# Key rows formed on PE and messages formed on GpSimd in the first graph attention

## Chip, cores and metric

The kernel runs on one core of a Trainium2 chip. The time is device microseconds (us) of one execution of the whole program, which is four graph layers with a mixer and a feed-forward part each. The change touches the first graph layer alone.

## What is computed

The reference's first graph layer is an attention over edges. With `xn` the normalised rows of 3125 nodes and 50000 edges `src -> dst`, sorted by `dst`, per head h of 8 heads of 32 numbers:

```
q, k, v = xn @ Wq + bq, xn @ Wk + bk, xn @ Wv + bv
score[e, h] = sum over 32 of k[dst[e], h] * q[src[e], h] / sqrt(32)
alpha[e, h] = softmax of score over the edges with the same dst
out[n, h]   = sum over edges e with dst[e] = n of alpha[e, h] * v[src[e], h]
```

(In the kernel the gathered row of an edge's `src` holds a scaled query half and a value half, 512 numbers, and the row of its `dst` holds the key, 256 numbers.)

## The kernel before

The nodes lie in 25 tiles of 125. The edges, sorted by destination, lie in 124 groups of 512, each padded so that all its edges end in one node tile; a group is 4 columns of 128 edges. `first_graph_tables` (L1834) makes the rows: `rows_stage` runs once for query and value (stored to the DRAM table `g0_table`) and once for the keys (`g0k`, stored to the DRAM table `g0_keys`), 25 tiles each. `attention_edge_stage` (L1583) then goes through the groups. Every engine has its own program written out by hand: a prologue, a loop whose body holds 8 turns, and an epilogue, all made by `skewed` (L161). In turn n an engine serves several groups at once, each at another step, so that the steps of one group lie in successive turns:

- GpSimd, group n+3: 4 indirect DMAs gather the query and value rows of `src` (`got`, L1666) and 4 gather the key rows of `dst` (`keyed`, L1668). They wait for `added`, which VectorE (DVE) gives after the sum of group n-1 or later groups.
- DVE, group n+3: `place` (L1769), the one-hot matrix of the edge's node in its tile. Group n+2: `prod` = keys times queries (L1779), two small one-hot digits (L1782), the sums over 32 that give `score` (L1786). Group n+1: the running maximum, four halving steps over `spaced` (L1794), a reduction (L1796), `new` (L1800), `drop` (L1803). Group n: the sum of messages goes from PSUM to `acc` (L1810). Group n+1 again: `shifted` (L1814), the rescaling of `acc` (L1820), the relation one-hot (L1823), and the message = value times weight (L1827).
- TensorE (PE), in this order: transposes of `place` for group n+3 (L1718), transpose of `score` for group n+2 (L1723), the maximum carried from nodes back to edges for group n+1 (`M` below, L1731, it waits for `maxed`), 8 matmuls `spread` for group n+2 into 4 PSUM banks used in turn (L1741), and the sum of the messages of group n+1 (`pa`, 4 matmuls, L1747).
- ScalarE (ACT): evacuates `placet` (L1682), makes `expanded` (L1688), the two exponentials (L1694, L1696) and the 8 copies of the `spread` banks to `spaced` (L1705).

Each f32 matmul shows in the profile as two passes, so 4 of them are 8 instructions. Within an engine nothing overtakes; a semaphore wait holds all that is behind it. An instruction of group n+2 in turn n is that group's next step in turn n+1, one place further. So the order of the lines within a turn, and the waits between the engines, set the time of a turn, and 124 turns make the stage.

Of the kernel before, what the change touches and what calls it, by code (L numbers as in the profile page):

```python
# [1582 lines left out]
def attention_edge_stage(nc, R, name, table, keys, masks_in, acc):  # L1583
# [13 lines left out]
    with ExitStack() as ctx:  # L1597
        def sem(n):
            return nc.alloc_semaphore(f"{name}_{n}")

        def sb(n, shape, dt=F32):
# [5 lines left out]
        place = sb("place", [128, DEPTH, GT, P])  # L1607
        keyed = sb("keyed", [128, DEPTH, GT, D])
        placet = sb("placet", [P, DEPTH, GT, 128])
# [13 lines left out]
        shifted = sb("shifted", [128, 2, GT, H0])  # L1623
        spread = ctx.enter_context(nc.psum_tensor(f"{name}_spread", [P, 4, 512], F32))
        pt = ctx.enter_context(nc.psum_tensor(f"{name}_pt", [128, 512], F32))
# [6 lines left out]
                 "have_expanded", "spread_out", "copied", "maxed", "max_spread", "shifted", "exped", "messaged", "summed",  # L1632
                 "added", "masks_in", "dropped", "falls")
        (ordered, placed, turned, evacuated, scored, scores_turned, have_expanded, spread_out,
         copied, maxed, max_spread, have_shifted, exped, messaged, summed, added, masks_loaded,
         dropped, falls) = (sem(n) for n in names)
        block = ctx.enter_context(nc.Block())
# [17 lines left out]
        @block.gpsimd  # L1655
        def _(pool):
            def turn(n, k):
                g, s, sl = n + 3, (k + 3) % DEPTH, (k + 3) % LONG
# [12 lines left out]
            skewed(pool, NG, turn)  # L1671

        @block.scalar
        def _(act):
# [3 lines left out]
            def turn(n, k):  # L1678
# [21 lines left out]
                if there(g):  # L1700

                    for u in range(2 * GT):
                        j, h = u // 2, (u % 2) * 4
                        act.wait_ge(spread_out, g * (2 * GT) + (u + 1))
                        act.activation(spaced[:, j, h:h + 4, :], spread[:, u % 4, :].rearrange("p (h e) -> p h e", e=128),  # L1705
                                       ACT.Copy).then_inc(copied, 1)
# [46 lines left out]
        def _(dve):  # L1753
# [10 lines left out]
            def turn(n, k):  # L1764
# [41 lines left out]
                if there(n):  # L1806
# [4 lines left out]
                    dve.drain().then_inc(added, 1)  # L1811
                if there(g):
                    dve.wait_ge(max_spread, g + 1)
                    dve.tensor_tensor(shifted[:, s % 2, :, :], score[:, s, :, 0:H0],  # L1814
# [19 lines left out]
def first_graph_tables(nc, R, a):  # L1834

    table = nc.dram_tensor("g0_table", (N, 2 * D), F32).ap()
    keys = nc.dram_tensor("g0_keys", (N + 1, D), F32).ap()
    with ExitStack() as ctx:
        zero = ctx.enter_context(nc.sbuf_tensor("g0_zero", [1, D], F32))
# [20 lines left out]
        rows_stage(nc, R, "g0k", wsb[:, :, 2 * D:3 * D], D, finish_k,  # L1860
                   loads=[(wsb[:, :, 2 * D:3 * D], chunks_of(a["L0_gnn_Wk"], D)),
                          (bsb[:, 2 * D:3 * D], row_of(a["L0_gnn_bk"], P)), (keys[N:N + 1, :], zero[:, :])],
                   store=lambda t: keys[ds(t * P, P), :])
    return table, keys


def first_graph_layer(nc, R, a, table, keys):

# [3 lines left out]
    with ExitStack() as ctx:  # L1872
# [1467 lines left out]
def program(nc, a, out):  # L3340
    with ExitStack() as ctx:
# [17 lines left out]
        with nc.cleanup_on_exit():
# [75 lines left out]
```

## Time and profile before

| what | us |
|---|---|
| median of 3 runs (lowest to highest) | 7557.32 (7522.72 to 7576.34) |
| the profiled execution | 7546.87 |
| its span, first to last instruction | 7544.8 |
| first attention's edge stage in it, 943.5 to 2516.4 from the first to the last `new` | 1572.9 |

The profile holds one execution. Times are from its span's start. PE is matmul, PEld the weight load that overlaps it, POOL is GpSimd, SP is SyncE. A group of instructions shows its busy time, the mean of one, and the idle time of its engine just before it with what ended it ("issue": nothing that the profile shows). PEclk is the granted TensorE clock as a share of 2.4 GHz.

### The profile page before, as it was taken

To read this page: it belongs to the slowest core of one execution; us is meant where nothing else is said; L and a number is where in the kernel's file an instruction comes from. 1 tells how busy PE (TensorE), PEld (TensorE's weight loads), DVE (VectorE), ACT (ScalarE), POOL (GpSimd) and SP (SyncE) were. 2 spreads that over 40 slices of the span, in tenths; PEclk is the share of its full clock that TensorE was granted. 3 is DMA by queue.
4 is the path that set the end of the run, shared out by engine and by line. 5 is a ranking of instruction groups with operands and counts; after the bars stand their busy time and mean duration, and the time that the engine had idled before them with its cause. 6 is when DMAs were issued, how large, how long until landed. Compare 5 with 4: busy or idle time off the path is not lost. (4 is left out here: it accounts for less than half of the span.)

```text
span 7544.8 us, 68755 instructions
## 1 busy us (share of the span) xinstructions
PE 4270.5 (57%) x17043; PEld 3056.4 (41%) x17043; DVE 3441.7 (46%) x8398; ACT 1926.9 (26%) x5018; POOL 3706.2 (49%) x3581
## 2 busy tenths in 40 slices
PE   0023566666666488276665671555448964776428
PEld 0001344444444367135544561343237852544315
DVE  6700467677777611535554115643361115443461
ACT  0000155555655222003343110000012211443201
POOL 0776167677767155206665452666204433665300
PEclk9995777777767699698877795777669987898759
DMA  0001134444444166233335222333405542333500
GB/s 37 3 13 26 53 117 127 118 127 129 128 121 126 41 191 188 63 142 88 88 89 71 83 84 68 92 91 92 52 14 180 190 131 76 89 90 80 54 20 17
DMA packets 390973, 677.40 MB, mean 90 GB/s; under 512 B 127989, under 2 KB 257180, under 8 KB 387124
## 3 DMA queue, kind: packets, MB, share of 16 engines
q0 software_dynamic: 188992, 431.92, 22.8%
q1 hardware_dynamic: 201638, 241.74, 9.7%
q8 instruction: 114, 1.87, 0.1%
q14 instruction: 229, 1.88, 0.1%
HBM read 591.29 MB, written 81.90 MB: 89 GB/s over the span
## 5 line engine op out<-in xcount | busy, mean ns | idle before, releaser
L1666 POOL DMA_INDIRECT g0e_got<-g_table,g0e_rc x496 | 590.3, 1190 | 463.3 <-DMA g0e_rc<-rec_dst 183.8
L1425 POOL DMA_INDIRECT g1e_got<-g_table,g1e_rc x496 | 475.1, 958 | 552.7 <-DMA g1e_rc<-rec_dst 294.4
L1425 POOL DMA_INDIRECT g3e_got<-g_table,g3e_rc x496 | 489.3, 987 | 369.3 <-issue 131.4
L1425 POOL DMA_INDIRECT g2e_got<-g_table,g2e_rc x496 | 475.3, 958 | 347.9 <-issue 140.1
L1668 POOL DMA_INDIRECT g0e_keyed<-g_keys,g0e_rc x496 | 552.4, 1114 | 159.8 <-issue 156.1
L1492 PE MATMUL g2e_pa<-g2e_got,g2e_placew 128*125 128x256 f32 x992 | 339.3, 505 | 382.0 <-DVEq L1578 259.4
L257 POOL DMA_INDIRECT rec_dst<-bydst_rc,bydst_sloti x391 | 402.4, 1029 | 296.7 <-DVEq L449 175.5
L1705 ACT ACTIVATE g0e_spaced<-g0e_spread 125x512 bf16<-125x512 f32 x992 | 513.3, 618 | 93.6 <-PE g0e_spread L1741 56.1
L2611 PE MATMUL f_p<-f_w2s,f_hid 128*128 128x256 f32 (+1 forms) x2176 | 500.0, 387 | 36.9 <-ACT f_hid L2631 25.5
L2600 PE MATMUL f_p<-f_xt,f_w1s 128*128 128x256 f32 (+1 forms) x2176 | 494.7, 385 | 26.3 <-issue 17.3
L1741 PE MATMUL g0e_spread<-g0e_expanded,g0e_by_tile 128*125 128x512 bf16 x992 | 455.6, 618 | 94.2 <-issue 47.3
L2631 ACT ACTIVATE f_hid<-f_p,f_b1s 128x256 f32<-128x256 f32 (+1 forms) x544 | 247.8, 471 | 865.1 <-PE f_p L2600 542.8
L2600 PEld LDWEIGHTS f_p<-f_xt,f_w1s 128*128 128x128 f32 x2176 | 420.3, 194 | 88.4 <-issue 21.0
L2611 PEld LDWEIGHTS f_p<-f_w2s,f_hid 128*128 128x128 f32 (+1 forms) x2176 | 410.0, 192 | 113.0 <-ACT f_hid L2631 53.1
L257 POOL DMA_INDIRECT rec_src<-bysrc_rc,bysrc_sloti x391 | 379.9, 972 | 119.2 <-issue 119.2
L1492 PEld LDWEIGHTS g2e_pa<-g2e_got,g2e_placew 128*125 128x125 f32 x992 | 240.1, 253 | 466.6 <-issue 421.0
L1731 PE MATMUL g0e_pt<-g0e_new,g0e_placet 125*128 125x8 f32 x992 | 186.0, 316 | 418.3 <-DVEq L1801 344.8
L2566 POOL DMA_INDIRECT f_got<-f_rows,f_of_slot x176 | 185.7, 1055 | 409.5 <-PE f_pt L2588 287.2
L515 PE MATMUL ln_pt<-identf,XN 125*128 125x125 f32 x200 | 44.2, 365 | 582.3 <-DVE XN L493 510.8
L1794 DVE TENSOR_TENSOR g0e_spaced<-g0e_spaced 125x2048 bf16<-125x2048 bf16 x496 | 326.8, 659 | 90.2 <-issue 31.2
L1731 PEld LDWEIGHTS g0e_pt<-g0e_new,g0e_placet 125*128 125x128 f32 x992 | 174.9, 265 | 445.8 <-issue 367.9
L1747 PE MATMUL g0e_pa<-g0e_msg,g0e_place 128*125 128x272 f32 x992 | 328.4, 487 | 2.2 <-DVEq L1829 2.2
(652 smaller groups left out, 8537.0 us busy)
## 6 DMA issues: line engine op xcount, KB each, us to landing
f_w1s<-in_L_ffn_W SPq DMA_DIRECT2D x32, 1024.0 KB
f_w2s<-in_L_ffn_W SPq DMA_DIRECT2D x32, 1024.0 KB
g_table<-g1t_out SPq DMA_DIRECT2D x25, 1000.0 KB
f_w1s<-in_L_ffn_w SPq DMA_DIRECT2D x40, 512.0 KB
f_w2s<-in_L_ffn_w SPq DMA_DIRECT2D x40, 512.0 KB
f_results<-f_y SPq DMA_DIRECT2D x72, 256.0 KB
f_b2s<-in_L_ffn_b SPq DMA_DIRECT2D x80, 128.0 KB
f_rows<-XN SPq DMA_DIRECT2D x3, 3125.0 KB
```

Source lines behind the costliest of these rows:

```text
L257: pool.indirect_dma_start(self.rec, bass.IndirectOffsetOnAxis(self.sloti[:, c:c + 1], 0), self.rc[:, c, :], None).then_inc(scattered, 16)
L1425: pool.indirect_dma_start(got[:, g % GOTS, j, :], None, table, bass.IndirectOffsetOnAxis(rc[:, g * GT + j, idx:idx + 1], 0))\
L1492: last = pe.matmul(pa[x % adds][:, 0:width], placew[:, g % 3, j, :], got[:, g % GOTS, j, 0:width], start=(j % each == 0), stop=(j % each = ...
L1666: pool.indirect_dma_start(got[:, s, j, :], None, table, bass.IndirectOffsetOnAxis(rc[:, sl, j, R_IDX:R_IDX + 1], 0)).then_inc(got_in[s], 16)
L1668: pool.indirect_dma_start(keyed[:, s, j, :], None, keys, bass.IndirectOffsetOnAxis(rc[:, sl, j, R_KEY:R_KEY + 1], 0)).then_inc(got_in[s], 16)
L1705: act.activation(spaced[:, j, h:h + 4, :], spread[:, u % 4, :].rearrange("p (h e) -> p h e", e=128), ACT.Copy).then_inc(copied, 1)
L1731: last = pe.matmul(pm[:, j * H0:(j + 1) * H0], placet[:, s, j, :], new[:, s % 2, :], start=True, stop=True)
L1741: pe.matmul(spread[:, u % 4, :], by_tile[:, j, :], expanded[:, s % 2, h:h + 4, :], start=True, stop=True).then_inc(spread_out, 1)
L1747: last = pe.matmul(pa[:, 0:W], place[:, s, j, :], msg[:, s % 2, j, :], start=(j == 0), stop=(j == GT - 1))
L1794: dve.tensor_tensor(a, a, b, ALU.max)
L2600: last = pe.matmul(p1[n % 4][:, 0:TS], w1s[:, weights_of(s), c, f * 128:(f + 1) * 128], xt[:, s % 2, c, :], start=(c == 0), stop=(c == KC ...
L2611: last = pe.matmul(p2[n % 2][:, 0:D], hid[:, f, j * RP:(j + 1) * RP], w2s[:, weights_of(s), f, :], start=(f == 0), stop=(f == NF - 1))
```

## The change

The `g0k` stage no longer stores the key rows to DRAM. DVE writes them over the resident normalised rows (`R.XN`), which nothing reads again before they are made anew. In the edge stage the 4 key gathers, their buffer `keyed` and the DRAM table go. Instead PE forms the 512 key rows of a group from the node tile: 4 f32 matmuls `kq` of `placet` (the transposed one-hot, 125 x 128) by the tile's 125 x 256 keys, whose place is read from `tile_dst` into a register. DVE's `prod` reads them from PSUM in two halves. `kq` takes 2 PSUM banks, so `spread` has 3 banks and not 4. The message multiplication goes from DVE to GpSimd, where it stands behind the gathers of the turn. The relation one-hot is moved ahead of the wait for `max_spread`.

```diff
-        keyed = sb("keyed", [128, DEPTH, GT, D])
...
-        spread = ctx.enter_context(nc.psum_tensor(f"{name}_spread", [P, 4, 512], F32))
+        spread = ctx.enter_context(nc.psum_tensor(f"{name}_spread", [P, 3, 512], F32))
+        kq = ctx.enter_context(nc.psum_tensor(f"{name}_kq", [128, GT, D], F32))
...
+            def message(g, k):
+                s = k % DEPTH
+                pool.wait_ge(exped, g + 1)
+                parts = msg[:, s % 2, :, 0:Z].rearrange("p j (h e) -> p j h e", e=DZ)
+                pool.tensor_tensor(parts[:, :, :, 0:DH], got[:, s, :, D:2 * D].rearrange("p j (h e) -> p j h e", e=DH),
+                                   parts[:, :, :, DH:DZ].broadcast_to([128, GT, H0, DH]), ALU.mult)
+                pool.drain().then_inc(messaged, 1)
+
             def turn(n, k):
+                gather(n, k)
+                if there(n + 1):
+                    message(n + 1, k + 1)
...
-                    pool.indirect_dma_start(keyed[:, s, j, :], None, keys,
-                                            bass.IndirectOffsetOnAxis(rc[:, sl, j, R_KEY:R_KEY + 1], 0)).then_inc(got_in[s], 16)
...
-                        pe.wait_ge(copied, g * (2 * GT) + (u + 1))
-                        pe.matmul(spread[:, u % 4, :], by_tile[:, j, :], expanded[:, s % 2, h:h + 4, :], start=True,
+                        pe.wait_ge(copied, g * (2 * GT) + (u + 2 if u >= 2 else u + 3))
+                        pe.matmul(spread[:, u % 3, :], by_tile[:, j, :], expanded[:, s % 2, h:h + 4, :], start=True,
                                   stop=True).then_inc(spread_out, 1)
+                g, s = n + 3, (k + 3) % DEPTH
+                if there(g):
+                    pe.reg_load(tile_reg, R.tile_dst[0:1, ds(g, 1)])
+                    tile = pe.snap(tile_reg, min_val=0, max_val=NT - 1)
+                    pe.wait_ge(evacuated, g + 2)
+                    if not isinstance(g, int) or g > 0:
+                        pe.wait_ge(scored, g)
+                    for j in range(GT):
+                        last = pe.matmul(kq[:, j, :], placet[:, s, j, :], keys[:, ds(tile * D, D)], start=True, stop=True)
+                        if j % 2:
+                            last.then_inc(keyed, 1)
                 g, s = n + 1, (k + 1) % DEPTH
                 if there(g):
                     pe.wait_ge(messaged, g + 1)
...
-                    dve.wait_ge(got_in[s], landed(g, s, 2 * GT))
-                    dve.tensor_tensor(prod[:, :, :], keyed[:, s, :, :], got[:, s, :, 0:D], ALU.mult)
+                    dve.wait_ge(got_in[s], landed(g, s, GT))
+                    for j in range(0, GT, 2):
+                        dve.wait_ge(keyed, g * 2 + (j // 2 + 1))
+                        dve.tensor_tensor(prod[:, j:j + 2, :], kq[:, j:j + 2, :], got[:, s, j:j + 2, 0:D], ALU.mult)
...
-                    dve.wait_ge(exped, g + 1)
-                    parts = msg[:, s % 2, :, 0:Z].rearrange("p j (h e) -> p j h e", e=DZ)
-                    dve.tensor_tensor(parts[:, :, :, 0:DH], got[:, s, :, D:2 * D].rearrange("p j (h e) -> p j h e", e=DH),
-                                      parts[:, :, :, DH:DZ].broadcast_to([128, GT, H0, DH]), ALU.mult)
-                    dve.drain().then_inc(messaged, 1)
+                    dve.drain()
...
         def finish_k(dve, t, ps, out):
-            dve.tensor_tensor(out, ps[:, 0:D], bsb[:, 2 * D:3 * D], ALU.add)
+            dve.tensor_tensor(node_tile(R.XN, t), ps[:, 0:D], bsb[:, 2 * D:3 * D], ALU.add)
...
-                   store=lambda t: keys[ds(t * P, P), :])
-    return table, keys
```

On PE, in one turn of the loop, the rows before from the last `spread` on (each number at a row's end is the count of matmuls):

```order
L1741 MATMUL g0e_spread<-g0e_expanded,g0e_by_tile 125x512
L1747 MATMUL g0e_pa<-g0e_msg,g0e_place 125x272 x4
L1718 MATMUL g0e_pt<-identf,g0e_place 125x128 x4
L1723 MATMUL g0e_ps<-identf,g0e_score 128x128
L1729 REGISTER_ALU
L1731 MATMUL g0e_pt<-g0e_new,g0e_placet 128x8 x4
```

and the same place now:

```order
L1754 MATMUL g0e_spread<-g0e_expanded,g0e_by_tile 125x512
L1758 ISA
L1758 TENSOR_LOAD tile_dst
L1764 ISA
L1764 MATMUL g0e_kq<-XN,g0e_placet 128x256 x4
L1771 MATMUL g0e_pa<-g0e_msg,g0e_place 125x272 x4
L1731 MATMUL g0e_pt<-identf,g0e_place 125x128 x4
L1736 MATMUL g0e_ps<-identf,g0e_score 128x128
```

A register load and the 4 `kq` matmuls of group n+3 now stand between the `spread` matmuls of group n+2 and `pa` of group n+1.

On DVE, one turn of the loop before, from the rescaling of `acc` to the first step of the maximum:

```order
L1820 TENSOR_TENSOR g_acc<-g_acc,g0e_alpha 125x264
L1823 TENSOR_TENSOR g0e_msg<-iota,g0e_rc 128x4x8
L1827 TENSOR_TENSOR g0e_msg<-g0e_got,g0e_msg 128x4x8x32
L1769 TENSOR_TENSOR g0e_place<-iota,g0e_rc 128x500
L1773 ISA
L1773 TENSOR_LOAD tile_dst
L1779 TENSOR_TENSOR g0e_prod<-g0e_keyed,g0e_got 128x1024
L1782 TENSOR_TENSOR g0e_score<-iota,g0e_rc 128x4x12 x2
L1786 TENSOR_REDUCE g0e_score<-g0e_prod 128x4x8
L1791 ISA
L1794 TENSOR_TENSOR g0e_spaced<-g0e_spaced 125x2048
```

and now:

```order
L1849 TENSOR_TENSOR g_acc<-g_acc,g0e_alpha 125x264
L1793 TENSOR_TENSOR g0e_place<-iota,g0e_rc 128x500
L1797 ISA
L1797 TENSOR_LOAD tile_dst
L1804 ISA
L1805 TENSOR_TENSOR g0e_prod<-g0e_kq,g0e_got 128x512
L1804 REGISTER_ALU
L1805 TENSOR_TENSOR g0e_prod<-g0e_kq,g0e_got 128x512
L1808 TENSOR_TENSOR g0e_score<-iota,g0e_rc 128x4x12 x2
L1812 TENSOR_REDUCE g0e_score<-g0e_prod 128x4x8
L1817 ISA
L1820 TENSOR_TENSOR g0e_spaced<-g0e_spaced 125x2048
```

The message is gone from between the rescaling and `place`; `prod` is two halves, each behind a wait for `kq`, and the maximum of the group before (group n+1, when `prod` is of n+2) still stands behind `prod`.

## Rows read from the trace of the kernel before

**Rows 1.** Windows: the edge stage from first to last `new`, then one turn.
```profile
core 0: us, PE busy (x) PEld busy (x) DVE busy (x) ACT busy (x) POOL busy (x), PEclk, DMA share, GB/s
943.50:2516.40 1572.90, 1006.05 (x3558) 663.74 (x3558) 1130.73 (x2208) 904.42 (x2335) 1120.30 (x969) 0.73 0.42 123
2207.93:2219.35 11.42, 7.27 (x29) 4.83 (x29) 9.26 (x18) 7.47 (x19) 9.08 (x8) 0.84 0.44 133
```

**Rows 2.** Timeline of DVE over that turn: start us, us, engine, line, operation [idle before].
```profile
2210.63 1.21 DVE L1827 TENSOR_TENSOR g0e_msg<-g0e_got,g0e_msg 128x1024 f32<-128x1024 f32 x1
2211.96 0.68 DVE L1769 TENSOR_TENSOR g0e_place<-iota,g0e_rc 128x500 f32<-128x500 f32 x1
2212.85 1.23 DVE L1779 TENSOR_TENSOR g0e_prod<-g0e_keyed,g0e_got 128x1024 f32<-128x1024 f32 x1 [0.21 <-issue]
...
2215.82 2.87 DVE L1794 TENSOR_TENSOR g0e_spaced<-g0e_spaced 125x2048 bf16<-125x2048 bf16 x4 [0.21 <-issue]
```

**Rows 3.** Timeline of PE over that turn.
```profile
2208.26 1.42 PE L1731 MATMUL g0e_pt<-g0e_new,g0e_placet 125*128 125x8 f32 x8 [4.02 <-DVEq L1801]
2209.53 3.41 PE L1741 MATMUL g0e_spread<-g0e_expanded,g0e_by_tile 128*125 128x512 bf16 x8
2212.78 2.00 PE L1747 MATMUL g0e_pa<-g0e_msg,g0e_place 128*125 128x272 f32 x8
...
2215.70 0.33 PE L1723 MATMUL g0e_ps<-identf,g0e_score 128*128 128x128 f32 x1 [0.49 <-DVEq L1787]
2219.68 1.87 PE L1731 MATMUL g0e_pt<-g0e_new,g0e_placet 125*128 125x8 f32 x8 [3.65 <-DVEq L1801]
```

**Rows 4.** Timeline of ACT over that turn.
```profile
2209.97 0.26 ACT L1696 ACTIVATE g0e_msg<-g0e_shifted 128x32 f32<-128x32 f32 x1 [1.31 <-DVEq L1816]
2210.39 2.56 ACT L1705 ACTIVATE g0e_spaced<-g0e_spread 125x512 bf16<-125x512 f32 x5 [0.17 <-PE g0e_spread L1741]
...
2216.48 2.17 ACT L1688 ACTIVATE g0e_expanded<-g0e_ps,g0e_masks 128x128 bf16<-128x128 f32 x8
```

**Rows 5.** Lines by form, PE, edge stage (943 to 2517).
```profile
L1741 PE MATMUL g0e_spread<-g0e_expanded,g0e_by_tile 128*125 128x512 bf16 x984 | 452.1, 618 | 91.9 <-issue 45.0 <-ACT g0e_spaced L1705 32.9 <-ACTq L1689 12.3
L1747 PE MATMUL g0e_pa<-g0e_msg,g0e_place 128*125 128x272 f32 x984 | 324.4, 486 | 0.0
```

**Rows 6.** Timeline of PE, `pa` of another turn.
```profile
1040.89 3.83 PE L1747 MATMUL g0e_pa<-g0e_msg,g0e_place 128*125 128x272 f32 x8
```

**Rows 7.** Source of a register load on PE in another stage; ns min/median/max.
```profile
L1479 PEldq TENSOR_LOAD <-tile_dst x124: 295/301/493, 3375.1 to 4113.6; - x124
```

**Rows 8.** Tile `g0qv_ps`: a DVE sum of 512 numbers read from PSUM; ns min/median/max.
```profile
L1847 DVE TENSOR_TENSOR g0qv_out<-g0qv_ps,g_b x25: 691/692/693, 525.6 to 760.7; 125x512 f32<-125x512 f32 x25
```

**Rows 9.** Lines by form, POOL, edge stage (930 to 2510).
```profile
L1666 POOL DMA_INDIRECT g0e_got<-g_table,g0e_rc x490 | 584.6, 1193 | 278.0 <-DVEq L1811 142.9 <-issue 135.1
L1668 POOL DMA_INDIRECT g0e_keyed<-g_keys,g0e_rc x490 | 546.8, 1116 | 158.0 <-issue 154.3 <-DVEq L1811 3.7
```

**Rows 10.** Timeline of POOL over that turn, a short gather and the longest.
```profile
2208.89 0.95 POOL L1668 DMA_INDIRECT g0e_keyed<-g_keys,g0e_rc  x1 [0.30 <-issue]
...
2212.97 1.93 POOL L1666 DMA_INDIRECT g0e_got<-g_table,g0e_rc  x1 [0.30 <-issue]
```

**Rows 11.** Lines by form, POOL, whole span: arithmetic-like instructions, ns mean.
```profile
L317 POOL IOTA sort_gid<- 128x496 f32 x1 | 0.5, 549 | 28.1 <-POOLq L3345 28.1
...
L205 POOL TENSOR_SCALAR_AFFINE_SELECT identf<-identf 128x128 f32<-128x128 f32 x1 | 0.3, 286 | 0.0
```

**Rows 12.** Tile `g0k_out`: what DVE waited for before it (us, times).
```profile
  PE g0k_ps L592: 19.4, 8
  DMA g_keys<-g0k_out: 11.2, 17
```

**Rows 13.** Timeline, end of the key stage.
```profile
802.51 0.42 DVE L1858 TENSOR_TENSOR g0k_out<-g0k_ps,g_b 125x256 f32<-125x256 f32 x1 [0.65 <-DMA g_keys<-g0k_out]
807.10 0.40 SPq L552 DMA_DIRECT2D m_w<-in_L_mix_W_qkv  x1
```

More of the change, by code:

```diff
@@ L1632, in attention_edge_stage @@
                  "have_expanded", "spread_out", "copied", "maxed", "max_spread", "shifted", "exped", "messaged", "summed",
-                 "added", "masks_in", "dropped", "falls")
+                 "added", "masks_in", "dropped", "falls", "keyed")
         (ordered, placed, turned, evacuated, scored, scores_turned, have_expanded, spread_out,
          copied, maxed, max_spread, have_shifted, exped, messaged, summed, added, masks_loaded,
-         dropped, falls) = (sem(n) for n in names)
+         dropped, falls, keyed) = (sem(n) for n in names)
         block = ctx.enter_context(nc.Block())
@@ L1656, in _, with gather @@
         def _(pool):
+            def message(g, k):
[5 more added lines that the diff above has]
+                pool.drain().then_inc(messaged, 1)
             def turn(n, k):
+                gather(n, k)
+                if there(n + 1):
+                    message(n + 1, k + 1)
+            def gather(n, k):
                 g, s, sl = n + 3, (k + 3) % DEPTH, (k + 3) % LONG
@@ L1704, in turn @@
                         act.wait_ge(spread_out, g * (2 * GT) + (u + 1))
-                        act.activation(spaced[:, j, h:h + 4, :], spread[:, u % 4, :].rearrange("p (h e) -> p h e", e=128),
+                        act.activation(spaced[:, j, h:h + 4, :], spread[:, u % 3, :].rearrange("p (h e) -> p h e", e=128),
                                        ACT.Copy).then_inc(copied, 1)
@@ L1711, in _ @@
         def _(pe):
+            tile_reg = pe.alloc_register(f"{name}_pe_tile")
             def turn(n, k):
@@ L1812, in turn @@
                 if there(g):
+                    rels = [128, GT, 8]
+                    dve.tensor_tensor(msg[:, s % 2, :, Z:W], R.iota[:, 0:8].rearrange("p (a e) -> p a e", a=1).broadcast_to(rels),
+                                      rcf[:, (k + 1) % LONG, :, R_REL:R_REL + 1].broadcast_to(rels), ALU.is_equal)
                     dve.wait_ge(max_spread, g + 1)
@@ L1821, in turn @@
                                       .broadcast_to([P, H0, DZ]), ALU.mult)
-                    rels = [128, GT, 8]
-                    dve.tensor_tensor(msg[:, s % 2, :, Z:W], R.iota[:, 0:8].rearrange("p (a e) -> p a e", a=1).broadcast_to(rels),
-                                      rcf[:, (k + 1) % LONG, :, R_REL:R_REL + 1].broadcast_to(rels), ALU.is_equal)
-                    dve.wait_ge(exped, g + 1)
-                    parts = msg[:, s % 2, :, 0:Z].rearrange("p j (h e) -> p j h e", e=DZ)
-                    dve.tensor_tensor(parts[:, :, :, 0:DH], got[:, s, :, D:2 * D].rearrange("p j (h e) -> p j h e", e=DH),
-                                      parts[:, :, :, DH:DZ].broadcast_to([128, GT, H0, DH]), ALU.mult)
-                    dve.drain().then_inc(messaged, 1)
+                    dve.drain()
             skewed(dve, NG, turn)
@@ L1836, in first_graph_tables @@
     table = nc.dram_tensor("g0_table", (N, 2 * D), F32).ap()
-    keys = nc.dram_tensor("g0_keys", (N + 1, D), F32).ap()
     with ExitStack() as ctx:
-        zero = ctx.enter_context(nc.sbuf_tensor("g0_zero", [1, D], F32))
         wsb = ctx.enter_context(nc.sbuf_tensor("g0_w", [128, KC, 3 * D], F32))
         bsb = ctx.enter_context(nc.sbuf_tensor("g0_b", [P, 3 * D], F32))
-        def zeros(dve):
-            dve.memset(zero[:, :], 0.0)
         def finish(dve, t, ps, out):
@@ L1850, in finish @@
             dve.tensor_scalar(out[:, 0:D], out[:, 0:D], float(DH) ** -0.5, None, ALU.mult)
-        rows_stage(nc, R, "g0qv", wsb[:, :, 0:2 * D], 2 * D, finish, before=zeros,
+        rows_stage(nc, R, "g0qv", wsb[:, :, 0:2 * D], 2 * D, finish,
                    loads=[(wsb[:, :, 0:D], chunks_of(a["L0_gnn_Wq"], D)), (wsb[:, :, D:2 * D], chunks_of(a["L0_gnn_Wv"], D)),
@@ L1857, in finish_k, with first_graph_layer @@
         def finish_k(dve, t, ps, out):
-            dve.tensor_tensor(out, ps[:, 0:D], bsb[:, 2 * D:3 * D], ALU.add)
+            dve.tensor_tensor(node_tile(R.XN, t), ps[:, 0:D], bsb[:, 2 * D:3 * D], ALU.add)
         rows_stage(nc, R, "g0k", wsb[:, :, 2 * D:3 * D], D, finish_k,
                    loads=[(wsb[:, :, 2 * D:3 * D], chunks_of(a["L0_gnn_Wk"], D)),
-                          (bsb[:, 2 * D:3 * D], row_of(a["L0_gnn_bk"], P)), (keys[N:N + 1, :], zero[:, :])],
-                   store=lambda t: keys[ds(t * P, P), :])
-    return table, keys
-def first_graph_layer(nc, R, a, table, keys):
+                          (bsb[:, 2 * D:3 * D], row_of(a["L0_gnn_bk"], P))])
+    return table
+def first_graph_layer(nc, R, a, table):
     DZ = DH + 1
@@ L1876, in first_graph_layer @@
         acc = sb("acc", [P, NT * W])
-        attention_edge_stage(nc, R, "g0e", table, keys, a["spread_masks"], acc[:, :])
+        attention_edge_stage(nc, R, "g0e", table, R.XN, a["spread_masks"], acc[:, :])
         z = sb("z", [P, NT, H0])
@@ L3353, in program @@
                 normalize_stage(nc, R, "ln0", R.X, R.XN)
-                table, keys = first_graph_tables(nc, R, a)
+                table = first_graph_tables(nc, R, a)
                 softmax_mixer(nc, R, "m0", a["L0_mix_W_qkv"], a["L0_mix_W_out"], a["L0_mix_b_out"])
@@ L3357, in program @@
         with nc.cleanup_on_exit():
-            first_graph_layer(nc, R, a, table, keys)
+            first_graph_layer(nc, R, a, table)
         with nc.cleanup_on_exit():
```

## The prediction

> **What bounds the kernel now.** I read the windows first: the edge stage of the first attention takes 1572.9 us from the first to the last `new`, 123 steps, so 12.79 us a turn; DVE is busy for 1130.7 of it, POOL for 1120.3, PE for 1006.1 [rows 1]. No engine is full by its busy time, so one turn has to be read in order of time. I took one without disturbance, 11.42 us long. On DVE the reader sees a nearly unbroken line: message 2210.63, `place` 2211.96, `prod` 2212.85, maximum from 2215.82, idle only 0.2 at a time [rows 2]. PE in the same turn stands idle for 3.65 us until DVE gives `maxed`, then runs M, `spread` and `pa` [rows 3]. So DVE's line bounds the clean turn: M to M is 2219.68 - 2208.26 = 11.42.
>
> POOL is close behind. Its gathers take 584.6 + 546.8 us and the idle before them 278.0 + 158.0, of which only 146.6 is a wait for DVE [rows 9]; the rest, (1567 - 147) / 122 = 11.6 us a turn, is its own work and issue. Two engines of nearly one turn each, and a mean turn 1.37 us above the clean one: both are relieved by this change, and that is the case for it. What speaks against it is the order in which PE gets to the new matmuls.
>
> **The change, part by part.**
>
> *DVE loses the message.* From its start to `place` is 2211.96 - 2210.63 = 1.33 us [rows 2]. It gains a little in `prod`: 512 numbers with one input in PSUM take 0.69 [rows 8], two halves 1.38 instead of 1.23. Net -1.18 us a turn of DVE work. The relation one-hot goes on existing, ahead of a wait.
>
> *PE gains `kq`.* Four f32 matmuls of 256 columns; the nearest row is `pa`, four of 272, right behind `spread` as `kq` will be. In this turn `pa` takes 2.00 [rows 3], so 2.00 x 256/272 = 1.88 for `kq`. Over the stage it is 324.4/123 = 2.64 [rows 5], so 2.48; at its slowest 3.83 [rows 6], so 3.60. The spread of these goes with the granted clock, 0.73 over the stage and 0.84 in this turn, a mixture of its two levels of 1.2 and 2.4 GHz [rows 1]. The register load in front takes 0.30 on PE's sequencer [rows 7] and lies partly under the last `spread`: between 0 and 0.5 with its waits, I take 0.25.
>
> *`spread` loses a bank.* The last of 8 matmuls now waits for the fifth copy and not the fourth. Copies come 2.56/5 = 0.51 apart [rows 4]; the cost is between 0 (PE slower than ACT) and 0.51, I take 0.5, as in this turn PE keeps step with the copies.
>
> *The new chain.* `prod` of group n+3 now needs `kq` of n+3, which PE makes in the turn before, behind `spread` of n+2, which is behind M of n+1. And on DVE the maximum of n+2, which releases the next M, is queued behind that `prod`. So a ring closes that did not exist: M, `spread`, `kq`, `prod`, sums, maximum, M. Its length from the clean turn:
> - M's start to where `pa` starts now: 2212.78 - 2208.26 = 4.52 [rows 3]
> - third bank 0.5, register load 0.25, `kq` 1.88
> - hand-over to DVE 0.2, an estimate, as between `place` and `prod` (2212.64 to 2212.85 [rows 2])
> - second half of `prod` 0.69; the first half lies beside `kq`
> - end of `prod` to the maximum, that is digits and sums: 2215.82 - 2214.08 = 1.74 [rows 2]
> - maximum to the next M: 2219.68 - 2215.82 = 3.86 [rows 2, 3].
>
> Sum 13.64 us against 11.42: +2.22. DVE, which would be done with `place` by about 2211.3, waits some 4 us for `kq`; the 1.18 that it saved ends in that wait.
>
> *What hangs behind `kq` on PE.* `pa` and the two transposes move back. `score`'s transpose would start near 2215.41 + 2.0 + 0.6 = 2218.0; with its 0.33, an ACT copy of 0.6 and `expanded` at 2.17 [rows 3, 4] `spread` could go on at 2221.1, and the ring needs it only at 2221.9 + 1.27. So these stay hidden, with 2 us to spare.
>
> *POOL.* Four gathers go, at 1.116 each plus about 0.32 of issue [rows 9]: 5.7 us a turn. The message comes. No row shows a two-input product on POOL. The nearest are a generated row of 496 numbers in 0.549 and a one-input select of 128 in 0.286 [rows 11]: 1.1 us to 2.3 us for 1024 numbers, 4.6 if the second input costs as much again; I take 2.3, by the one that reads. Its cover: it can start when the exponential ends (2210.23 [rows 4]) and is wanted by `pa` behind `kq`, at 2212.78 + 0.75 + 1.88 = 2215.41: 5.2 us, so it costs nothing. The next gathers queue behind it on POOL, but they feed a `prod` two turns later.
>
> The Trainium skill, "GPSIMD Engine Reference" (section Performance versus the Vector engine), gives 4497 ns for a two-input sum of 2048 numbers on GpSimd, 1.96 times DVE's; an estimate from it is 2.25 us here, also within the cover. No run here shows it yet.
>
> In this trace a gather on POOL takes 0.95 at its shortest but 1.93 when it starts beside `prod` [rows 10, 2], so the two engines already get in each other's way. If a message on POOL kept DVE's `place` out until it is done, `place` (0.68) and the first half of `prod` (0.69) must still be over by 2215.41: the message may then last 2215.41 - 1.37 - 2210.23 = 3.8 us, not 5.2. The Trainium skill, "SBUF — State Buffer" (section Who interferes with whom), states such a rule: a DVE instruction with two inputs in SBUF and a GpSimd instruction that reads SBUF exclude one another for the whole instruction. By it the sum stays and the cover is 3.8.
>
> *Key stage.* No store, so DVE stops waiting for it: 11.2 us in 17 waits, most of which PE's pace would take anyway [rows 12], and the last landing, part of the 4.2 us between DVE's last key and the next stage's load [rows 13], goes. Between 0 and 15, I take -7.
>
> *From a turn to the stage.* The clean turn gives +2.22. Two corrections pull apart: at the stage's mean clock `kq` is 0.6 longer; and some of the 1.37 us by which the mean turn exceeds the clean one is POOL's and DVE's, which now have slack. I take +2.3 for 124 turns: +285. Sum: 7546.9 + 285 - 7 = 7825. The median of the runs is 10 above the profiled execution, less than their own spread. Bounds: no bank, no load, fast `kq`, and all 1.37 hidden gives 12.79, that is +0; slow `kq` 3.60 with all else at its end gives 15.6, +4.2 or 520 us.
>
> **Rivals.**
>
> *DVE is relieved and the turn follows it (faster).* One mechanism: `kq` is done before DVE asks, so DVE's -1.18 counts in each turn: -146, with the key stage 7394. For it: DVE's unbroken line and POOL's load. Against it: in the clean turn DVE reaches `prod` near 2211.5 and `kq` ends near 2215.4. It decides only if PE were 3.9 us earlier, and PE's M, `spread` order gives no way to it. 5%.
>
> *The disturbances vanish.* The ring is 13.64 long but the mean turn is too, because POOL's and DVE's share of the 1.37 us lies in their new waits: 13.64 - 12.79 = 0.85 x 124 = 105, so 7645. For it: POOL's 11.6 us a turn [rows 9]. Against it: `spread` alone has 91.9 us of idle before it that is ACT's and issue's [rows 5], and the ring runs through it. 14%; a third of that within 1%.
>
> *POOL's message is the late one.* Beyond 3.8 to 5.2 us every us of it adds to each turn. At 8 us, that is 2.8 more: 7825 + 347 = 8172. For it: an unseen operation with a broadcast input. Against it: the row that reads would have to be off by three times. 8%.
>
> *No difference.* DVE's gain and a shorter `kq` cancel. 2%.
>
> **How the numbers follow.** The ring has 71%, of which nearly all lies between 7670 and 8000. A measurement of this kernel tells about 1% from no change (75 us). Faster by over 1%: 5%. Within 1%: 5% from the vanishing disturbances, 2% from no difference, 1% from the ring's low end: 8%. Slower: 87%. The range of 7650 to 7990 leaves out the fast rival, the slow message, and some 6% at the ends.
>
> **What would show it.** Right: DVE idle before `prod` for 3 to 4 us in most turns, released by `kq`; M to M near 14 us in undisturbed turns and the stage near 1850; PE's wait before M still about 3.6; POOL idle before the message for several us. The register load shows as a gap of up to 0.5 behind `spread`. Wrong: DVE's line unbroken with `kq` early; or DVE idle before `place`, or PE idle before `pa`, with POOL's message as releaser; or a message longer than 4 us; or `kq` near 3.6 with the granted clock at its lower level throughout.

## The result and the profile after

The changed kernel takes 7748.62 us (median of 10 runs, 7742.37 to 7758.87) against 7556.96 for the kernel before (10 runs, 7522.72 to 7589.12): a ratio of 1.0259, 95% interval 1.0239 to 1.0278, so +192 us. The profiled execution has a span of 7755.7 us, 210.9 more than the one before. It splits up by the first and the last `new`: the edge stage runs from 910.5 to 2734.3 = 1823.8 us, +250.9; it begins 33.0 earlier; what is left over, -7.0, lies behind it. A turn is 1823.8/123 = 14.83 us, +2.04.

First the windows of the changed kernel, the stage and then five pieces of one turn of nearly median length (M, `spread`, `kq`, `pa` and the rest; columns as in [rows 1]):

```profile
core 0: us, PE busy (x) PEld busy (x) DVE busy (x) ACT busy (x) POOL busy (x), PEclk, DMA share, GB/s
910.50:2734.30 1823.80, 1328.30 (x4534) 862.51 (x4534) 1209.64 (x2207) 890.19 (x2327) 715.51 (x607) 0.76 0.26 71
...
2196.59:2197.87 1.28, 1.28 (x8) 1.28 (x9) 0.93 (x4) 0.21 (x1) 0.00 (x0) 0.69 0.00 0
2197.87:2202.10 4.23, 4.17 (x9) 1.40 (x9) 2.90 (x3) 3.55 (x8) 2.12 (x2) 0.50 0.03 4
2202.18:2204.85 2.67, 2.67 (x9) 2.25 (x10) 0.67 (x1) 0.65 (x2) 2.06 (x3) 0.67 0.32 95
2204.85:2206.85 2.00, 2.00 (x11) 1.67 (x10) 1.75 (x5) 0.00 (x0) 1.64 (x2) 1.00 0.69 180
2206.85:2211.34 4.49, 0.76 (x6) 0.39 (x5) 3.69 (x8) 2.77 (x9) 0.00 (x0) 0.93 0.29 97
```

The same pieces of the clean turn of before (M, `spread`, `pa`) show the granted clock that the prediction's ring was added up at, the last column but two:

```profile
2208.26:2209.53 1.27, 1.27 (x8) 1.27 (x9) 0.74 (x3) 0.21 (x1) 0.96 (x2) 0.71 0.43 116
2209.53:2212.78 3.25, 3.25 (x10) 1.51 (x11) 2.57 (x5) 2.64 (x6) 2.52 (x3) 0.59 0.58 182
2212.78:2214.78 2.00, 2.00 (x11) 1.67 (x10) 1.85 (x4) 1.34 (x4) 1.81 (x1) 1.00 0.23 76
```

POOL is relieved (1120.3 before, 715.5 now), yet DVE, which lost the message, is busy for longer (1130.7 before, 1209.6 now). The timeline of the same turn, of all engines in one, says why (compare [rows 2, 3]):

```profile
2196.59 1.44 PE L1744 MATMUL g0e_pt<-g0e_new,g0e_placet 125*128 125x8 f32 x8 [3.65 <-DVEq L1827]
2197.87 4.23 PE L1754 MATMUL g0e_spread<-g0e_expanded,g0e_by_tile 128*125 128x512 bf16 x8
2198.67 2.06 POOL L1661 TENSOR_TENSOR g0e_msg<-g0e_got,g0e_msg 128x1024 f32<-128x1024 f32 x1 [7.42 <-ACTq L1709]
2198.99 2.27 DVE L1793 TENSOR_TENSOR g0e_place<-iota,g0e_rc 128x500 f32<-128x500 f32 x1
2202.18 2.83 PE L1764 MATMUL g0e_kq<-XN,g0e_placet 125*128 x8
2204.18 0.69 DVE L1805 TENSOR_TENSOR g0e_prod<-g0e_kq,g0e_got 128x512 f32<-128x512 f32 x1 [2.92 <-PE g0e_kq L1764]
2204.85 2.00 PE L1771 MATMUL g0e_pa<-g0e_msg,g0e_place 128*125 128x272 f32 x8
2205.05 0.69 DVE L1805 TENSOR_TENSOR g0e_prod<-g0e_kq,g0e_got 128x512 f32<-128x512 f32 x1 [0.17 <-PE g0e_kq L1764]
2207.47 2.87 DVE L1820 TENSOR_TENSOR g0e_spaced<-g0e_spaced 125x2048 bf16<-125x2048 bf16 x4 [0.20 <-issue]
2211.34 1.87 PE L1744 MATMUL g0e_pt<-g0e_new,g0e_placet 125*128 125x8 f32 x8 [3.65 <-DVEq L1827]
```

The ring of the prediction can be read off line by line: M 2196.59, `spread`, `kq` from 2202.18, the second `prod` at 2205.05, the maximum at 2207.47, M again at 2211.34. PE waits for DVE for 3.65 us before M, and DVE waits for PE for 2.92 us before `prod`: each engine is idle while the other works. DVE's `place`, 0.68 before, takes 2.27: it runs beside POOL's message and ends 0.5 us after it. Over the stage, the lines by form (930 to 2740):

```profile
L1793 DVE TENSOR_TENSOR g0e_place<-iota,g0e_rc 128x500 f32<-128x500 f32 x120 | 249.4, 2078 | 50.5 <-issue 43.1
L1805 DVE TENSOR_TENSOR g0e_prod<-g0e_kq,g0e_got 128x512 f32<-128x512 f32 x242 | 166.4, 691 | 323.3 <-PE g0e_kq L1764 318.0 <-issue 4.4
...
L1679 POOL DMA_INDIRECT g0e_got<-g_table,g0e_rc x480 | 459.0, 956 | 273.9 <-issue 273.9
L1661 POOL TENSOR_TENSOR g0e_msg<-g0e_got,g0e_msg 128x1024 f32<-128x1024 f32 x122 | 249.9, 2048 | 825.9 <-ACTq L1709 825.9
...
L1754 PE MATMUL g0e_spread<-g0e_expanded,g0e_by_tile 128*125 128x512 bf16 x971 | 489.8, 654 | 11.1 <-ACT g0e_spaced L1716 9.9
L1764 PE MATMUL g0e_kq<-XN,g0e_placet 125*128 x968 | 330.2, 499 | 15.2 <-issue 9.1
L1771 PE MATMUL g0e_pa<-g0e_msg,g0e_place 128*125 128x272 f32 x979 | 248.2, 396 | 2.9 <-POOLq L1663 2.9
L1744 PE MATMUL g0e_pt<-g0e_new,g0e_placet 125*128 125x8 f32 x976 | 195.4, 328 | 443.5 <-DVEq L1827 443.5
```

DVE's idle time before `prod` is 323.3 us, of which 318.0 ends with `kq`. POOL waits 825.9/122 = 6.8 us for the message's weights, and PE waits for the message for 2.9 us in all: POOL is on no path.

**What went before the stage.** The key stage, from its first key matmul (773.98 before, 751.70 after) to the mixer's first load, now runs at PE's pace, a key every 0.86 us with no wait for a store; its last lines (compare [rows 13]):

```profile
775.16 0.42 DVE L1875 TENSOR_TENSOR XN<-g0k_ps,g_b 125x256 f32<-125x256 f32 x1 [0.44 <-PE g0k_ps L592]
776.02 0.42 DVE L1875 TENSOR_TENSOR XN<-g0k_ps,g_b 125x256 f32<-125x256 f32 x1 [0.44 <-PE g0k_ps L592]
776.76 0.40 SPq L552 DMA_DIRECT2D m_w<-in_L_mix_W_qkv  x1
```

That is 807.10 - 773.98 = 33.1 us before and 776.76 - 751.70 = 25.1 now: -8.0. The first key matmul itself comes 22.3 us earlier, at the end of instructions that the change does not touch. It is a difference between executions: in experiments 3 and 8 below, which keep the key stage of before, it comes at 744.2 and 746.2. There the mixer's first load starts at 786.2 and 785.5; in the change and the experiments with the new key stage it starts between 776.4 and 779.9. So the missing store is worth 6 to 10 us.

### The profile page after: what moved, and what is told of

Same layout as the page of the kernel before. It is cut to its first block and busy times, and to the rows that moved or that the text cites. A ratio compares the mean times of both kernels' runs of the same rounds, so it can differ in the third digit from the quotient of the medians.

```text
span 7755.7 us, 71256 instructions
## 1 busy us (share of the span) xinstructions
PE 4599.8 (59%) x18035; PEld 3259.3 (42%) x18036; DVE 3516.2 (45%) x8397; ACT 1915.9 (25%) x5018; POOL 3290.4 (42%) x3209
## 3 DMA queue, kind: packets, MB, share of 16 engines
q8 instruction: 115, 1.88, 0.1%
## 5 line engine op out<-in xcount | busy, mean ns | idle before, releaser
L1679 POOL DMA_INDIRECT g0e_got<-g_table,g0e_rc x496 | 475.0, 958 | 434.0 <-issue 280.6
L1661 POOL TENSOR_TENSOR g0e_msg<-g0e_got,g0e_msg 128x1024 f32<-128x1024 f32 x124 | 254.0, 2048 | 843.9 <-ACTq L1709 843.9
L1754 PE MATMUL g0e_spread<-g0e_expanded,g0e_by_tile 128*125 128x512 bf16 x992 | 500.4, 654 | 13.4 <-ACT g0e_spaced L1716 9.9
L1764 PE MATMUL g0e_kq<-XN,g0e_placet 125*128 x992 | 339.0, 500 | 16.0 <-issue 10.0
```

The source lines that it names most:

```text
L1661: pool.tensor_tensor(parts[:, :, :, 0:DH], got[:, s, :, D:2 * D].rearrange("p j (h e) -> p j h e", e=DH), parts[:, :, :, DH:DZ].broadcast_ ...
L1679: pool.indirect_dma_start(got[:, s, j, :], None, table, bass.IndirectOffsetOnAxis(rc[:, sl, j, R_IDX:R_IDX + 1], 0)).then_inc(got_in[s], 16)
L1754: pe.matmul(spread[:, u % 3, :], by_tile[:, j, :], expanded[:, s % 2, h:h + 4, :], start=True, stop=True).then_inc(spread_out, 1)
L1764: last = pe.matmul(kq[:, j, :], placet[:, s, j, :], keys[:, ds(tile * D, D)], start=True, stop=True)
```

## Experiments

The times are medians; ratios are against the kernel before on the same chip: 7548.93 us for experiments 1, 2, 4 and 5, 7503.26 for experiments 3, 6, 7 and 8. On the second chip the kernel before is 45.7 us faster, so between the two chips I compare ratios; a difference of a few tens of us between a run of the one and a run of the other shows nothing by itself.

**1. Where `kq` stands on PE.** The change with one block moved: the register load and the four `kq` matmuls stand behind the transposes, ahead of M, and no more behind `spread`.

```diff
                     pe.transpose(ps[:, 0:128], score[:, s, :, :].rearrange("p j h -> p (j h)"), R.identf[:, :])\
                         .then_inc(scores_turned, 1)
+                g, s = n + 3, (k + 3) % DEPTH
+                if there(g):
+                    pe.reg_load(tile_reg, R.tile_dst[0:1, ds(g, 1)])
...
+                    for j in range(GT):
+                        last = pe.matmul(kq[:, j, :], placet[:, s, j, :], keys[:, ds(tile * D, D)], start=True, stop=True)
...
                 g, s = n + 1, (k + 1) % DEPTH
...
-                g, s = n + 3, (k + 3) % DEPTH
...
```

> The changed kernel with the 4 kq matmuls moved on PE from behind spread to ahead of M, where PE waits for the maximum. Theory of the ring (the turn grew because kq stands between spread and prod, and the next maximum behind prod): the ring opens, a turn is DVE's line again, shorter by the message, or PE's own work of 11 to 12 us; 124 turns at about 11.6 instead of 14.84, so about 7350 us (7290 to 7450), below both kernels. Rival, kq's work itself or the message on GpSimd costs the time wherever kq stands: 7700 to 7750.

Measured: 7408.75 us, ratio 0.9803 (0.9748 to 0.9857). With the same matmuls it is 340 us below the change. Windows of this kernel, the stage and three pieces of a turn (`kq`, M, `spread`):

```profile
906.80:2373.90 1467.10, 1138.11 (x4526) 740.33 (x4526) 1192.95 (x2207) 890.14 (x2327) 797.64 (x607) 0.89 0.32 88
...
2203.82:2205.80 1.98, 1.98 (x8) 1.44 (x8) 1.59 (x5) 1.98 (x8) 1.45 (x2) 1.00 0.39 101
2206.03:2206.95 0.92, 0.92 (x9) 0.92 (x9) 0.72 (x3) 0.21 (x1) 0.00 (x0) 1.00 0.64 151
2206.95:2210.77 3.82, 2.82 (x11) 1.07 (x10) 3.17 (x6) 3.13 (x7) 2.06 (x1) 1.00 0.13 41
```

The turn falls to 1467.1/123 = 11.93 us. `kq` fills what was PE's wait before M; what is left of it stands in the list of PE's waits over the stage (us in total, times, longest):

```profile
PE g0e_pt L1755 <- DVEq L1827: 85.2, 97, 2.9
```

85.2 us in place of 443.5. PE's long wait is gone, and the granted clock is 1.00 all through the pieces above, 0.89 over the stage against 0.76. Part of the gain is that clock: M takes 1.08 us a turn where it took 1.60, `kq` 2.15 where it took 2.73. DVE's line is now the bound, with the held `place` in it; its timeline in that turn:

```profile
2207.83 2.06 POOL L1661 TENSOR_TENSOR g0e_msg<-g0e_got,g0e_msg 128x1024 f32<-128x1024 f32 x1 [2.25 <-ACTq L1709]
2208.15 2.28 DVE L1793 TENSOR_TENSOR g0e_place<-iota,g0e_rc 128x500 f32<-128x500 f32 x1
...
2210.65 1.29 DVE L1805 TENSOR_TENSOR g0e_prod<-g0e_kq,g0e_got 128x512 f32<-128x512 f32 x2 [0.23 <-issue]
```

DVE no longer waits for `kq`: the two halves of `prod` follow at once.

**2. `kq` without the message's move.** The change with the message back on DVE.

```diff
-            def message(g, k):
...
-                if there(n + 1):
-                    message(n + 1, k + 1)
...
-                    dve.drain()
+                    dve.wait_ge(exped, g + 1)
...
+                    dve.tensor_tensor(parts[:, :, :, 0:DH], got[:, s, :, D:2 * D].rearrange("p j (h e) -> p j h e", e=DH),
+                                      parts[:, :, :, DH:DZ].broadcast_to([128, GT, H0, DH]), ALU.mult)
+                    dve.drain().then_inc(messaged, 1)
```

> The changed kernel with the message multiplication back on DVE; kq on PE as in the changed kernel. Theory of the ring: DVE has about 2.5 us of waiting before prod in a median turn, which takes in the 1.33 us of the message, so 7749 us, give or take 20. Rival, the message on GpSimd is what comes late: the turn shortens by its 2.05 us or part of it, 7500 to 7700.

Measured: 7778.03 us (7756.34 to 7783.69), ratio 1.0288 (1.0232 to 1.0344). The median is 29 above the forecast, so the 20 of leeway were too few. The interval holds the change's 1.0259, and the turn of the profiled execution, 14.75 us, is the change's 14.83; but this execution is the fastest of the four. So inside the ring no gain from the message on POOL is shown, and if there is one it is some tens of us, where DVE's 1.33 us in each of 123 turns would be 164. DVE even has more idle time before `prod` with the message than without, 364.2 us against 323.3, as `place` is what it was before:

```profile
L1795 DVE TENSOR_TENSOR g0e_prod<-g0e_kq,g0e_got 128x512 f32<-128x512 f32 x244 | 168.4, 692 | 364.2 <-PE g0e_kq L1754 290.2 <-issue 72.9
...
L1783 DVE TENSOR_TENSOR g0e_place<-iota,g0e_rc 128x500 f32<-128x500 f32 x121 | 82.3, 680 | 59.5 <-issue 48.5
```

**3. The message's move alone.** The kernel before, with the message on POOL behind the gathers and the relation one-hot ahead of the wait, keys still gathered.

```diff
+            def message(g, k):
...
             def turn(n, k):
+                gather(n, k)
+                if there(n + 1):
+                    message(n + 1, k + 1)
...
-                    dve.drain().then_inc(messaged, 1)
+                    dve.drain()
```

> The kernel before with the message multiplication on GpSimd and nothing else: 8 gathers a turn and the message, keys still gathered. Theory that GpSimd was nearly a full turn of work before (11.6 us) and the message adds 2.05 us and about 1 us of issue behind it: GpSimd becomes the bound at 13.4 to 15 us a turn, 7620 to 7820 us, most likely 7740. Rival, DVE's line alone sets the turn and it loses 1.33 us: about 7400.

Measured: 7639.2 us, ratio 1.0172 (1.0121 to 1.0223): +136, inside the expected range and below its likeliest value. POOL, with 8 gathers and the message, becomes the bound, and both DVE and PE wait for it (waits of this kernel over its stage: us in total, times, longest):

```profile
DVE g0e_prod L1792 <- DMA g0e_keyed<-g_keys,g0e_rc: 456.8, 121, 5.3
...
PE g0e_pa L1760 <- POOLq L1663: 209.4, 106, 4.2
```

A gather of queries and values takes 996 ns here, where it took 1193 [rows 9]. That DVE has lost the message is only part of it: in experiment 1 DVE has lost it too, and a gather takes 1127. Sorted by what DVE runs when a gather starts, the gathers of before take 1.68 us in the mean beside `prod` (117 of 992), 1.39 beside the writing of `msg` (128) and 0.95 beside an idle DVE; here one gather alone starts beside `prod`.

**4. `kq` twice.** The change with each of the four matmuls written twice, the second over the first.

```diff
-                        last = pe.matmul(kq[:, j, :], placet[:, s, j, :], keys[:, ds(tile * D, D)], start=True, stop=True)
+                        for again in range(2):
+                            last = pe.matmul(kq[:, j, :], placet[:, s, j, :], keys[:, ds(tile * D, D)], start=True, stop=True)
```

> The changed kernel with each kq matmul done twice in a row into the same place, so PE does 8 in place of 4. Theory of the ring: the whole second set lies on the ring but for the part that hides the first half of prod; 2.74 us by 124 turns is 340 us, so about 8090 (8000 to 8150). Rival, kq lies beside other work: 7749, give or take 30.

Measured: 7946.65 us, ratio 1.051 (1.0452 to 1.0568), 198 above the change, and less than the expected 8000 to 8150. `kq` grew from 330.2/121 = 2.73 us a turn to 4.35:

```profile
L1765 PE MATMUL g0e_kq<-XN,g0e_placet 125*128 x1952 | 530.2, 431 | 15.6 <-issue 8.8
```

That is 1.62 more, and the stage takes 2011.8 us, 188.0 more, or 1.53 a turn: nearly all that was added is in the time, so the ring runs through `kq`. The size was missed because I doubled a mean. The windows of one turn show when the clock comes back (M, `spread`, then `kq` in two halves):

```profile
2212.91:2214.63 1.72, 1.72 (x9) 1.72 (x9) 0.93 (x4) 0.21 (x1) 0.00 (x0) 0.50 0.00 0
2214.63:2218.79 4.16, 4.15 (x9) 1.39 (x9) 2.90 (x3) 3.56 (x8) 2.06 (x2) 0.50 0.03 4
2218.88:2220.70 1.82, 1.82 (x8) 1.64 (x9) 0.00 (x0) 0.63 (x2) 1.52 (x2) 0.97 0.19 32
2220.70:2222.47 1.77, 1.77 (x10) 1.54 (x10) 0.69 (x1) 0.00 (x0) 1.26 (x2) 1.00 0.69 192
```

The granted clock is 0.50 (1.2 GHz) through M and `spread` and 1.00 (2.4 GHz) by the second half of `kq`: what was added runs at the upper level.

**5. The message twice.** The change with the product made on POOL first into a spare tile, then into `msg`.

```diff
+                pool.tensor_tensor(spare[:, :, :].rearrange("p j (h e) -> p j h e", e=DH), got[:, s, :, D:2 * D].rearrange("p j (h e) -> p j h e", e=DH),
+                                   parts[:, :, :, DH:DZ].broadcast_to([128, GT, H0, DH]), ALU.mult)
                 pool.tensor_tensor(parts[:, :, :, 0:DH], got[:, s, :, D:2 * D].rearrange("p j (h e) -> p j h e", e=DH),
```

> The changed kernel with the message multiplication done twice on GpSimd, first into a spare tile. Theory of the ring: message time has 3.8 to 5.2 us of cover and twice 2.05 us is 4.1, so 7749 to 7790 us. Rival, GpSimd's message is the late one: 2.05 us by 124 turns more, about 8000. If DVE were kept from its two-input work for the whole message, place would start some 2 us later and prod with it in the turns where kq is early: up to 60 us more.

Measured: 7757.97 us, ratio 1.0256 (1.02 to 1.0312). Another 2.4 us on POOL in each turn (lines by form) costs nothing:

```profile
L1664 POOL TENSOR_TENSOR g0e_msg<-g0e_got,g0e_msg 128x1024 f32<-128x1024 f32 x120 | 284.0, 2366 | 0.0
L1662 POOL TENSOR_TENSOR g0e_spare<-g0e_got,g0e_msg 128x1024 f32<-128x1024 f32 x120 | 245.7, 2048 | 458.6 <-ACTq L1712 458.6
```

So 4.4 us of message stay within the cover. `place` takes 2090 ns here, hardly more than the change's 2078: it waits for the first product and runs while the second begins, which takes 0.32 us longer than the first.

**6. `kq` early and the message on DVE**, experiments 1 and 2 in one.

```diff
+                g, s = n + 3, (k + 3) % DEPTH
+                if there(g):
+                    pe.reg_load(tile_reg, R.tile_dst[0:1, ds(g, 1)])
...
                 g, s = n + 1, (k + 1) % DEPTH
...
-                if there(n + 1):
-                    message(n + 1, k + 1)
...
+                    dve.drain().then_inc(messaged, 1)
```

> kq ahead of M as in e1_kq_early, with the message multiplication back on DVE. In e1 DVE's place took 2.28 us beside GpSimd's message, where it takes 0.68 alone. Theory that the two engines exclude one another here, so that the message on GpSimd costs DVE 1.6 us for the 1.33 that it saves: 7320 to 7420 us, no slower than e1's 7409. Rival, the message on GpSimd is worth its 1.33 us a turn: 7409 + 165, about 7570.

Measured: 7354.0 us, ratio 0.9791 (0.9742 to 0.9841). The stage and `place`:

```profile
911.20:2342.50 1431.30, 1150.95 (x4529) 756.84 (x4527) 1140.12 (x2329) 890.12 (x2327) 476.56 (x480) 0.87 0.34 90
...
L1783 DVE TENSOR_TENSOR g0e_place<-iota,g0e_rc 128x500 f32<-128x500 f32 x121 | 82.2, 679 | 59.3 <-issue 48.3
```

The ratios 0.9791 and 0.9803 can't be told apart, so that this order is the faster one is not shown; the stage's 36 us against experiment 1 (1467.1) are between two chips. What is shown is that moving the message to POOL did not relieve DVE: with the message DVE is busy for 1140.1 us, without it for 1193.0 (experiment 1). The held `place` (+1.4 us in the mean) costs DVE more than the message that left (1.21 [rows 2]).

**7. `place` later.** Experiment 1 with the two halves of `prod` ahead of `place` on DVE, so that what runs beside the message has one input in PSUM.

```diff
             def turn(n, k):
+                g, s, sl = n + 2, (k + 2) % DEPTH, (k + 2) % LONG
+                if there(g):
+                    dve.wait_ge(got_in[s], landed(g, s, GT))
+                    for j in range(0, GT, 2):
...
-                    dve.wait_ge(got_in[s], landed(g, s, GT))
-                    for j in range(0, GT, 2):
...
```

> e1_kq_early with place moved on DVE from ahead of prod to behind it, so that beside GpSimd's message stands prod, which reads one input from PSUM. Theory that only DVE instructions with two inputs in SBUF are held: prod keeps its 0.69 us a half, the 1.6 us of place go, and the turn falls from 11.94 to 10.5 to 11.2, where PE's own work is next: 7220 to 7340 us, below every version so far. Rival, the held time only moves to prod: 7409, give or take 20.

Measured: 7318.43 us, ratio 0.975 (0.9701 to 0.9799), the fastest of all; it beats both kernels. Its lines (906.9 to 2307.6) and a message in the timeline:

```profile
L1794 DVE TENSOR_TENSOR g0e_prod<-g0e_kq,g0e_got 128x512 f32<-128x512 f32 x244 | 157.1, 685 | 133.9 <-DMA g0e_got<-g_table,g0e_rc 85.1 <-issue 48.8
...
L1799 DVE TENSOR_TENSOR g0e_place<-iota,g0e_rc 128x500 f32<-128x500 f32 x121 | 94.3, 779 | 0.0
```

```profile
2202.69 2.06 POOL L1661 TENSOR_TENSOR g0e_msg<-g0e_got,g0e_msg 128x1024 f32<-128x1024 f32 x1 [3.54 <-ACTq L1709]
2203.08 1.29 DVE L1794 TENSOR_TENSOR g0e_prod<-g0e_kq,g0e_got 128x512 f32<-128x512 f32 x2 [0.15 <-DMA g0e_got<-g_table,g0e_rc]
...
2204.28 1.00 DVE L1799 TENSOR_TENSOR g0e_place<-iota,g0e_rc 128x500 f32<-128x500 f32 x1
```

`prod` runs beside the message at its usual 0.69 and 0.60, and `place` is held for 0.1 us in the mean instead of 1.4. The stage takes 1400.7 us, 31 less than with the message on DVE on the same chip (experiment 6), and the time is 36 below it. This is the only order tried in which the move to POOL gained something; the new order of DVE with the message left on DVE was not run, so how much of the 36 is the order's own stays open. DVE now waits for the gathers, 85.1 us. The turn, 1400.7/123 = 11.39 us, is longer than the expected 10.5 to 11.2; that the time lies in its range is in part luck, as it was set by the other chip's level, which is 45.7 us higher.

**8. Three banks alone.** The kernel before, with 3 banks for `spread`.

```diff
-        spread = ctx.enter_context(nc.psum_tensor(f"{name}_spread", [P, 4, 512], F32))
+        spread = ctx.enter_context(nc.psum_tensor(f"{name}_spread", [P, 3, 512], F32))
...
-                        pe.wait_ge(copied, g * (2 * GT) + (u + 1))
+                        pe.wait_ge(copied, g * (2 * GT) + (u + 2 if u >= 2 else u + 3))
```

> The kernel before with spread in 3 PSUM banks in place of 4, nothing else. spread grows by about 0.5 us a turn. Theory that spread is not on the path of the kernel before, where PE waits 3.65 us for the maximum: 7549 us, give or take 25. Rival, the bank by itself costs 0.5 us in every turn: 7549 + 62, about 7610.

Measured: 7486.68 us (10 runs), ratio 0.9977 (0.9954 to 1.0001): 17 below this chip's 7503.26, so no cost, where the rival asked for 62 more. (The 7549 of the forecast is the other chip's level.) The median `spread` grows from 3.66 to 4.15 us, as in the change, and without the ring the time does not grow with it.

## Why the prediction was right, and where its sizes were off

Forecast 7825 (7650 to 7990), measured 7748.62: slower by 2.6%, by the mechanism named, in the range. By its steps, means over the turns of the stage beside the terms of the sum:

| step | forecast us | measured us |
|---|---|---|
| M to `spread` and 8 `spread` with the bank (4.52 + 0.5) | 5.02 | 1.46 + 4.13 = 5.59 |
| register load | 0.25 | 0.12 |
| `kq`, clean turn / mean clock | 1.88 / 2.48 | 1.99 at its fastest / 2.73 |
| hand-over to the second `prod` | 0.2 | 0.15 |
| second half of `prod` | 0.69 | 0.69 |
| to the maximum | 1.74 | 1.73 |
| maximum to M | 3.86 | 3.53 + 0.32 = 3.85 |
| a turn | 13.64 clean, 15.09 mean | 13.55 (10th percentile), 14.83 mean |

- *The ring.* Right: `kq` moved ahead of M breaks it (experiment 1), and what is added to `kq` behind `spread` shows up nearly whole (experiment 4). The register load is small, as it lies under the last `spread`. The bank adds 0.49 to `spread`, as forecast (experiment 8).
- *From a turn to the stage.* This is the step that was mis-sized: 15.09 = 12.79 + 2.3, 0.26 too long, 32 us of the stage. Two errors in it pull apart. The ring runs at a lower clock than the clean turn of before (0.50 in `spread` and 0.67 in `kq`, against 0.59 in `spread` and 1.00 in `pa`), so it is 14.83 - 13.64 = 1.19 longer and not 0.6: by the table 0.57 in M and `spread` and 0.85 in `kq`, less 0.13 in the register load and some hundredths. And the 1.37 us between mean and clean turn, of which I kept some 0.85, are gone as a whole: the means of the steps add up to 14.87, so of the turn's 14.83 nothing is left over for them. That 2.3 came so near to 2.04 is in part luck, since one error is 0.6 too little and the other 0.85 too much. In the kernel before DVE and ACT had long waits that the trace ends with "remote":

```profile
DVE g0e_shifted L1814 <- remote: 59.8, 8, 15.0
...
ACT g0e_placet L1682 <- remote: 94.9, 22, 9.6
```

  The changed kernel's stage has none; its longest turn is 16.3 us, that of before 25.6. The long turns sit at fixed places of the program: sorted by their place in the loop body of 8 turns, the turns of before take 11.4 to 15.4 us in the mean (experiment 8: 11.1 to 15.0), those of the change 14.2 to 15.3. So the rival "the disturbances vanish" was right in that they go; but the ring was not 13.64 in the mean, so its 7645 was too low. What these waits are for, and so why they go, stays open.
- *The bounds.* The lower one has a slip: 13.64 without the bank and the load is 12.89, not 12.79.
- *DVE loses the message.* No gain is shown, as forecast: the 1.2 us end in the held `place` and the wait for `kq` (experiment 2). The forecast wait of some 4 us is 318.0/121 = 2.6, since `place` takes up 1.4 of it.
- *POOL's message.* Forecast 2.3 us, measured 2.05, so far within the cover (experiment 5); the estimate from the figure of the Trainium skill, "GPSIMD Engine Reference" (section Performance versus the Vector engine), was 2.25. The rule of the Trainium skill, "SBUF — State Buffer" (section Who interferes with whom), agrees with these traces: `place`, two inputs in SBUF, goes from 680 to 2078 ns beside the message (experiment 2 against the change) and `prod`, with one input in PSUM, is not held (experiment 7). It did not change the sum, since `place` is over 2.9 us before `prod` may begin.
- *What hangs behind `kq`.* Right: `pa` waits for no one, and M is still released by DVE, after 443.5/122 = 3.6 us.
- *Key stage.* -8.0 against -7; over the other runs -6 to -10.
- *The sum.* Forecast and median are 76 us apart: 34 from the stage (+285 against +251), 22 from the earlier beginning of the key stage, which is not the change's, 4 more before the first `new`, 7 behind the stage, and 9 by which the median lies below the profiled execution (7757.42).
- *DVE is relieved* and *no difference* fell with the wait before `prod`.

## What to carry to other kernels

Work put on an idle engine costs by the place it gets in that engine's order, not by the engine's busy share: follow who waits for the first instruction behind it, and put it where the engine waits for somebody else anyway. With the same four matmuls behind `spread` the changed kernel is 2.6% slower than before, with them ahead of M 2.0% faster. A product given to GpSimd did not relieve DVE here while DVE's next instruction read two operands from SBUF; with instructions that read PSUM placed beside it, it ran without holding them up.

## What the runs showed of the hardware

- POOL's product of 1024 numbers held a DVE instruction with two inputs in SBUF almost to its end: `place` starts 0.32 us behind the message, and ends 0.53 us after it (2201.26 against 2200.73), about its own 0.68. The doubled product held it for the first one alone, and its second one took 2.37 us in place of 2.05.
- PE paid for its wait again after it: behind a wait of 3.65 us the granted clock is 0.50 to 0.69 in M and 0.50 in `spread`, and back at 1.00 in `pa`. Filling the wait with `kq` gave 0.89 over the stage in place of 0.76, and doubling `kq` cost 1.62 and not 2.73 us.
- Gathers of queries and values, 1193 ns before, take 956 in the change, 996 where only the message moved, 1127 in experiment 1. It goes by what DVE runs when they start: `prod` with both inputs in SBUF goes with 1.68 us in the mean (before), `prod` with one input in PSUM with 0.98 (experiment 1), the steps of the maximum, both inputs in SBUF, with 1.35 (experiment 1), an idle DVE with 0.95.
- Behind the message POOL is idle for 1.31 us in the median before the first gather (1.64 in experiment 3), between gathers for 0.30.
